# A vision tower on eight cores: edges and column maxima in one operation, products ordered by operand, projections begun on the high parts of the weights

### Which function is being tuned?

```python
gray  = einsum('bchw,c->bhw', x, w)
edges = conv(gray, scharr)                  # 2 filters, 3x3, SAME
h     = abs(edges).sum(axis=1) / 2          # tokens = rows, channels = columns: (32, 256, 256)
# attention, 16 heads of 16
xq = fake_quant(h, axis=-1)                 # 8 bit, one scale per column, from its max and min
wq = fake_quant(qkv_w, axis=0)
q, k, v = split(xq @ wq.T + qkv_b)
a  = softmax(fake_quant(q) @ fake_quant(k).T * scale) @ fake_quant(v)
h  = layernorm(h + fake_quant(a) @ fake_quant(proj_w).T + proj_b)
h  = layernorm(h + moe(h))                  # 16 experts, 4 chosen, and 2 shared
```

### Which lines change?

It does five things.

- Edges: one `tensor_tensor_reduce` adds the two filters and takes the column maximum; the separate `reduce_max` is gone.
- Convolution: the 18 products of a half image are ordered by operand, first the six of `high x high`, then `gray high x band low`, then `gray low x band high`. The wait for the low gray image stands ahead of the last six, and the first waits for the high parts alone.
- Second stage: ahead of it TensorE issues 20 products of 512 columns whose result is not used.
- Its first chunk runs all products with the high weights first, each behind the part that it needs, then those with the low weights.
- Column scale: the clamp at zero is left out, so two operations instead of three (edges are never negative).

```diff
+def keep_clock(nc, count, bank, identb, ints):
+    for _ in range(count):
+        nc.tensor.matmul(bank, identb[:, :], ints, start=True, stop=True)

                         def edges(i, a):
                             for k in range(KC):
                                 m = 2 * a + k
                                 dve.wait_ge(s_gx[m], i + 1)
-                                nc.vector.tensor_tensor(hT[:, k, i * CH + a * N:i * CH + a * N + N], gx[m][:, 0, :], gx[m][:, 1, :],
-                                                        ALU.add).then_inc(s_h[m], 1)
-
-                        def maxes(i, a):
-                            for k in range(KC):
-                                dve.wait_ge(s_h[2 * a + k], i + 1)
-                                nc.vector.reduce_max(cmax[:, k, 2 * i + a:2 * i + a + 1], hT[:, k, i * CH + a * N:i * CH + a * N + N], AXX).then_inc(s_cm, 1)
+                                nc.vector.tensor_tensor_reduce(hT[:, k, i * CH + a * N:i * CH + a * N + N], gx[m][:, 0, :], gx[m][:, 1, :], 1.0, -BIG,
+                                                               ALU.add, ALU.max, cmax[:, k, 2 * i + a:2 * i + a + 1]).then_inc(s_h[m], 1)
...
-                            maxes(i, 0)
...
-                            maxes(i, 1)
...
                         def conv(i, a):
-                            pe.wait_ge(s_gl[a], i + 1)
+                            pe.wait_ge(s_gh[a], i + 1)
                             for k in range(KC):
                                 m = 2 * a + k
                                 pe.wait_ge(s_h[m], i)
-                                for t in range(2):
-                                    for dx in range(3):
-                                        for q, (x_, w_) in enumerate(((gh, bh), (gl, bh), (gh, bl))):
+                                for q, (x_, w_) in enumerate(((gh, bh), (gh, bl), (gl, bh))):
+                                    if i == 0 and a == 0 and q == 1:
+                                        pe.wait_ge(s_bl, 1)
+                                    if k == 0 and q == 2:
+                                        pe.wait_ge(s_gl[a], i + 1)
+                                    for t in range(2):
+                                        for dx in range(3):
                                             last = nc.tensor.matmul(
                                                 pc[m][:, :, 126 * t:126 * t + 130],
...
-                        pe.wait_ge(s_bl, 1)
+                        pe.wait_ge(s_bh, 1)
...
+                        keep_clock(nc, 20, pv[3][:, :, :], identb, pint[:, :, :])
                         for n in range(NCH):
                             a = n % 2
                             pe.wait_ge(s_xr, n + 1)
                             if n == 0:
-                                pe.wait_ge(s_xr0, 1)
+                                for w in (whi, wlo):
+                                    for m in range(4):
+                                        for k in range(KC):
+                                            if w is whi and m == 0:
+                                                pe.wait_ge(s_wh, k + 1)
+                                                if k == 1:
+                                                    pe.wait_ge(s_xr0, 1)
+                                            if w is wlo and m == 0:
+                                                pe.wait_ge(s_wl, k + 1)
+                                            last = nc.tensor.matmul(pq[m][:, :], w[:, k, m * P:(m + 1) * P], xr[a][:, k, :],
+                                                                    start=(k == 0 and w is whi), stop=(k == 1 and w is wlo))
+                                        if w is wlo:
+                                            last.then_inc(s_q[m], 1)
+                                pe.wait_ge(s_wh, 4)
                                 pe.wait_ge(s_wl, 4)
-                            for m in range(4):
-                                if n > 0:
-                                    pe.wait_ge(s_qk, 4 * (n - 1) + m + 1)
+                            for m in range(4 if n > 0 else 0):
+                                pe.wait_ge(s_qk, 4 * (n - 1) + m + 1)
                                 for k in range(KC):
...
-                        link(nc.vector.tensor_scalar(csc[:, :], cm[:, :], 0.0, 1.0 / QMAX, ALU.max, ALU.mult))
-                        nc.vector.tensor_scalar(csc[:, :], csc[:, :], 1e-8, None, ALU.max).then_inc(s_cs, 1)
+                        nc.vector.tensor_scalar(csc[:, :], cm[:, :], 1.0 / QMAX, 1e-8, ALU.mult, ALU.max).then_inc(s_cs, 1)
```

More of the change, by code:

```diff
@@ L187, in build @@
                 s_spill = sem("edges_spilled")
-                s_cm = sem("cmax_part")
                 HALF = B // 2
```

### What did one profiled run look like?

The page is one execution under the profiler, slowest core; times in us unless marked ns, Lnnn a source line. Parts: engine busy times, 40 slices in busy tenths (PEclk is TensorE's granted clock), DMA queues, the critical chain, the costliest instruction groups (busy, mean ns, idle before and its releaser), DMA issues. The chain is left out here.

```text
span 964.1 us, 18010 instructions; the slowest of 8 cores (959.6 to 964.1 us)
## 1 busy us (share of the span) xinstructions
PE 876.4 (91%) x6709; PEld 593.3 (62%) x6788; DVE 744.0 (77%) x1582; ACT 524.4 (54%) x671; POOL 401.5 (42%) x465
## 2 busy tenths in 40 slices
PE   4999998999908999999999999999997499999996
PEld 4989997788702444444444444444443377788775
DVE  4888887699988999999999999999994464356323
ACT  3444544788602767787778777767776122222221
POOL 3247443487743323364456443333300623223322
PEclk9999999899956999999999999999999589999999
DMA  6645551396633233323321222122100100000000
GB/s 207 214 154 174 169 166 61 132 336 249 263 134 110 73 122 123 115 80 123 126 67 54 73 78 78 47 72 76 45 6 1 45 1 1 1 1 1 22 1 23
DMA packets 35335, 92.18 MB, mean 96 GB/s; under 512 B 6576, under 2 KB 16688, under 8 KB 35120
## 3 DMA queue, kind: packets, MB, share of 16 engines
q1 hardware_dynamic: 35248, 91.03, 27.7%
HBM read 59.68 MB, written 27.26 MB: 90 GB/s over the span
## 5 line engine op out<-in xcount | busy, mean ns | idle before, releaser
L1014 DVE TENSOR_REDUCE neg_max<-pS 128x2 f32<-128x512 f32 x512 | 342.1, 685 | 25.9 <-PE pS L860 18.5
L959 ACT ACTIVATE probs<-pST,exp_scale 128x1024 f32<-128x1024 f32 x256 | 281.3, 1114 | 128.5 <-PE pST L883 124.2
L860 PE MATMUL pS<-K,Q 128*128 128x512 bf16 x435 | 171.5, 395 | 9.8 <-DVE K L1007 7.4
L897 PE MATMUL pO<-probs,V 128*32 128x256 f32 x2048 | 163.4, 391 | 3.1 <-ACT ot L966 1.5
L883 PE MATMUL pST<-qT,K 128*128 128x256 bf16 x1024 | 154.2, 274 | 8.5 <-issue 4.6
L454 PE MATMUL pc<-band_hi,gray_hi 128*128 128x260 f32 x384 | 111.3, 290 | 16.6 <-POOL gray_lo L272 13.4
L883 PEld LDWEIGHTS pST<-qT,K 128*128 128x128 bf16 x1024 | 99.8, 98 | 39.3 <-issue 3.2
L860 PEld LDWEIGHTS pS<-K,Q 128*128 128x128 bf16 x512 | 49.6, 97 | 103.7 <-DVE neg_max L1014 63.0
L454 PE MATMUL pc<-band_hi,gray_lo 128*128 128x260 f32 x384 | 110.4, 288 | 0.0
L454 PE MATMUL pc<-band_lo,gray_hi 128*128 128x260 f32 x384 | 110.4, 287 | 0.0
L1249 POOL TENSOR_TENSOR prod_lo<-raw,prod_hi 128x512 fp32r<-128x512 f32 x36 | 47.3, 1313 | 129.5 <-ACT prod_hi L1320 129.5
(11 more groups left out here) (274 smaller groups left out, 1743.2 us busy)
## 6 DMA issues: line engine op xcount, KB each, us to landing
xin<-x SPq DMA_DIRECT2D x32, 768.0 KB, 4.5
raw<-qkv_scratch SPq DMA_DIRECT2D x32, 768.0 KB, 4.4
qkv_scratch<-qk SPq DMA_DIRECT2D x16, 1024.0 KB, 5.7
qkv_scratch<-vt SPq DMA_DIRECT2D x16, 512.0 KB, 2.9
K<-k_int SPq DMA_DIRECT2D x248, 16.0 KB, 1.8
gate_raw<-gate_t SPq DMA_DIRECT2D x4, 576.0 KB, 5.4
up_raw<-up_t SPq DMA_DIRECT2D x4, 576.0 KB, 5.4
down_raw<-down_t SPq DMA_DIRECT2D x4, 576.0 KB, 5.3
```

The lines of the kernel that those rows point to most:

```text
L860: nc.tensor.matmul(pS[c % 2][:, :, :], Q[r][:, g, qt * P:qt * P + P], K[r][:, g, 2 * h2:2 * h2 + 2, :], start=True, stop=True).then_inc(s_ ...
L897: last = nc.tensor.matmul(pO[32 * j:32 * j + 32, g % 2, :], V[r][:, kt, 8 * (g // 2) + 2 * j + g % 2, :], pr_[g % 2][:, j, kt, :], start=( ...
L959: nc.scalar.activation(pr_[g % 2][:, 2 * h2:2 * h2 + 2, :, :], pST[h2][:, :, :, :], ACT.Exp, scale=esc[:, 0:1]).then_inc(s_exp, 1)
L1014: nc.vector.tensor_reduce(nm[n % 2][:, qt, 4 * g + 2 * h2:4 * g + 2 * h2 + 2], pS[c % 2][:, :, :], AXX, ALU.max, negate=True).then_inc(s_r ...
```

### What were the times without the change?

| | us |
|---|---|
| median of 3 runs | 966.31 (966.07 to 968.09) |
| the profiled execution's own time | 965.85 |
| its span on the slowest core | 964.1 |
| TensorE busy | 876.4 (91%) |
| VectorE busy | 744.0 (77%) |
| ScalarE busy | 524.4 (54%) |
| GpSimd busy | 401.5 (42%) |
| mean granted TensorE clock, that core | 0.954 |

### What was expected?

TensorE was taken to bound the first stage, VectorE to lead the second from its first value chunk; start 1.4, waits 0.5 and boundary 4.0 sum to 5.9 us, giving 960.6 us, range 958.4 to 963.6.

### Faster or slower?

Change in run time: -1.0%.

| | us |
|---|---|
| kernel before, median of 4 runs | 967.01 (966.07 to 968.09) |
| changed kernel, median of 4 runs | 957.23 (955.67 to 959.4) |
| ratio, 95% interval | 0.9897 (0.9881 to 0.9912) |

The change makes the kernel 10 us faster. The forecast was 960.6 us in a range of 958.4 to 963.6: the right direction, but a gain of 5.9 us where 9.8 were measured, so too small by 40%. In some executions the cores of one die run at a lower granted clock and the time is some per cent longer; these are left out of every median and ratio here.

The account below looks back on a forecast made before the run.

Parts of the forecast that it names:

- its few waits for edges, some 2.8 us in all, may shrink by 0.5: First stage: TensorE's waits for edges, about 2.8 us in total, would shrink by 0.5 us.
- runs the edge products almost without a gap, so VectorE time saved inside it is worth little: First stage: TensorE was taken as the bound, so saving VectorE time there would bring little.
- The start: Start of the first stage: first products need only the high parts, so TensorE begins about 1.4 us earlier.
- The boundary: Between the stages: folded maxima, held clock and faster first products let VectorE begin the values 4.0 us earlier, 174.4 not 178.41.
- The fold of the last maxima: End of the first stage: the last two column maxima join the edge operation, saving about 0.6 of 0.74 us.
- the boundary without a held clock: Between the stages: if the clock falls despite the idle products, the boundary gives about 1.3 us, total 963.1 us.
- The time from there on is unchanged: Second stage: from VectorE's first values onward the time stays the same.
- The other side: First stage: new order or fused operation stretches 1152 edge products from 0.120 to 0.127 us, costing 8 us; slower 0.04.

### Why was the prediction wrong?

The kernel went from 967.01 to 957.23 us (ratio 0.9897, 0.9881 to 0.9912); 960.6 was forecast, from 1.4 us at the start, 0.5 us of waits inside the first stage, and 4.0 us at the boundary of the two stages. (These 5.9 us, taken from the 966.31 us of the table of the kernel before, give 960.4; the forecast stands 0.2 us above its own sum.)

**The main cause is the edge operation, for the most part through the order of VectorE's queue.** With the fused edge operation (the sum of the two filters and the column maximum in one) as the only change the kernel ran in 960.01 us (ratio 0.9926), 7 of the 10 us. The first stage fell from 150.99 to 144.57 us, as in the full change (144.77), and the barrier behind it came 0.64 us earlier. Before, one of the two pairs of column maxima in each round stood ahead of the next gray image in VectorE's queue. That image decides when ScalarE rounds its high part; behind this in ScalarE's queue stand the absolute values, and from them VectorE makes the edges for which TensorE waits: a loop through the queues of three engines, and TensorE waited at its end in nearly every round. The place counts for most of it: with that pair moved behind the gray image, the same work as before, the kernel ran in 961.8 us (ratio 0.9948, 5.0 us), and behind 62 us of the first stage no wait was left. Of the other 2.1 us, 0.64 are the maxima ahead of the barrier. The rest lies between 40 and 60 us, where VectorE goes from the other pair of maxima straight through the scales of the weights: TensorE's wait behind it stayed at 1.4 to 1.9 us with the first pair moved and was 0 to 0.7 with both fused. How much of this is the shorter work, and how much the place of the other pair, was not tried.

**The step that failed: "its few waits for edges, some 2.8 us in all, may shrink by 0.5".** Both numbers were too small. The 2.8 us is what the view of waits prints for TensorE on the slowest core, but a product is recorded for 0.28 us and the next starts 0.12 us behind its start, so each wait shows 0.16 us less than it cost and the shortest do not show. The count of products tells: 144 between 40 and 60 us and 157 between 80 and 100, where a window without a wait has 167. By starts, and without the 1.5 us of transposes, TensorE lost 6.1 to 6.7 us over the cores after 40 us, and 0.1 to 0.8 us with the change: the term of 0.5 us was the one that mattered, and the first stage became 6.2 us shorter. The premise behind it, that TensorE "runs the edge products almost without a gap, so VectorE time saved inside it is worth little", took a busy share for a bound. The Trainium skill, in Perfetto Trace Analysis, Identifying the Most-Contended Engine, states that the busy share of matmuls is not a good measure of how close a kernel is to the roofline, since pipelined instructions look smaller in the trace. This trace agrees that it hides what is lost: TensorE shows as busy for 19.59 of 20 us in a window with 157 of 167 products. Behind 62 us VectorE had idle time in every round, and still the edges came late: there the maxima did not lack time, they stood in the way.

**The start: right in size, and worth nothing by itself.** The first product did come earlier, by 1.1 us in the medians (forecast 1.4). But with the new order of products as the only change it came 1.8 us earlier, and the kernel took 967.12 us (ratio 0.9999): before 40 us, beyond the slow first products, TensorE lost 1.3 to 5.0 us over the cores (0 to 1.3 in the kernel before), most of it at a wait for the edges of the first round. ScalarE makes the absolute values for these behind the third image's high part, and that image landed at 16.4 to 20.4 us. With the same order and the weights loaded behind the fourth image, the third landed at 13.3 to 15.1 us and the fifth later; the wait went there and the kernel took 967.05 us. In the full change the start brought nothing that can be seen either: 7.1 us of the edge operation alone and 2.7 us of the second stage's start already make the 9.8 measured. The forecast followed the first product and not the next input that TensorE needs.

**The boundary: clock and fold right, 3.3 us instead of 4.0.** The fold of the last maxima into the edge operation gave 0.64 us (forecast 0.6). The clock held at its upper level, 2.4 GHz, as assumed (granted clock 1.00 behind the barrier, where it had been 0.55 in the window of 166 to 168 us before). The rest, from the second stage's first operation to the first values, fell from 11.80 us in the median to 9.14, so by 2.7 us and not by the 3.4 that were left of the forecast's 4.0. Two sizes were off. The forecast started from one core, where the old way took 12.20 us, while the cores lay between 11.0 and 12.3. And the sixteen products of q and k took 3.86 us at full clock, 0.24 each, not the 3.4 of half the spacing at half clock. The forecast also gave the gain to the idle products alone, and only 1.3 us to the boundary without a held clock. With the idle products left out the first values came 9.86 us behind the first operation, 1.9 us less than before and 2.6 with the fold: the products then start 1.6 us earlier on the high weights, and the clock is back 7.8 us behind the first operation in the median of the cores instead of 9.3. With the idle products, but with all weights awaited, it was 9.46. The parts overlap.

**"The time from there on is unchanged": right.** From the first values to the attention it was 99.55 us in both kernels, with VectorE busy for 98.4 of 99.5 us, and 686.0 us behind that.

**The other side, that the new order or the fused operation stretches every edge product, did not come.** Products kept their distance of 0.122 us in either order. The fused operation beside GpSimd's subtraction did stretch: 1.14 us for the one that began at 137.32 in the changed kernel, 0.42 us for the one at 158.23 with GpSimd at rest. The separate sum of the kernel before stretched in the same way, to 1.15 us for the one at 98.06, so nothing was lost against it. The Trainium skill, in SBUF — State Buffer, Who interferes with whom, states that a VectorE instruction with two inputs in SBUF contends with a GpSimd one that reads SBUF; the trace agrees:

```profile
137.32 1.14 DVE L403 CUSTOM_DVE_ANT_0 edges_T<-gx 128x256 f32<-128x256 f32 x1 [1.19 <-ACT gx L312]
```

```profile
136.87 1.30 POOL L278 TENSOR_TENSOR gray_lo<-gray,gray_hi 128x516 fp32r<-128x516 f32 x1 [2.00 <-ACT gray_hi L319]
```

### What carries over to other kernels?

Where TensorE seems to run without a gap, count its instructions in equal windows and compare with a full one; short waits hide in the overlap of pipelined records, and a dozen of them are microseconds. An operation that nobody waits for belongs behind the one that feeds the next round, in a moment when the engine waits anyway; here moving one pair of maxima brought 5.0 of the 7.1 us that fusing both brought. Where VectorE had no such moment, beside the scales of the weights, the wait stayed. An earlier start pays only if the second input is early too: follow the chain to the next landing before the gain is booked.

### What did the runs show of the hardware that was not expected?

A pause of TensorE early in the first stage can cost more than its length: with the new order alone, behind a wait of 3.2 us near 21 to 24 us, the granted clock of 20 to 40 us was 0.91, and the six products behind the wait took 1.55 us instead of 0.89. It need not: with the weights loaded later as well, behind a wait of 3.05 us near 31 to 34 us, the clock stayed at 1.00 and the six took 0.97 us.

The landing of the third image differs between cores that run the same program in the same execution, from 16.2 to 20.3 us in the kernel without idle products, where the first stage ended between 154.5 and 159.8 us.
